# Skewing attention bias parts in the DRAM stores instead of in the DRAM loads

### What is the reference?

```
def _rp_bucket(N):
    rel = jnp.arange(N)[None, :] - jnp.arange(N)[:, None]
    half = NUM_BUCKETS // 2
    return (jnp.clip(rel, -half, half) + half).astype(jnp.int32)
...
attn = jnp.einsum('bhid,bhjd->bhij', q, k)
rp = _rp_bucket(N)
idx = rp[None, None]
qL = jnp.einsum('bhid,hdm->bhim', q, rpe_k_table)
attn = attn + jnp.take_along_axis(qL, idx, axis=-1)
kL = jnp.einsum('bhjd,hdm->bhjm', k * scale, rpe_q_table)
attn = attn + jnp.swapaxes(jnp.take_along_axis(kL, idx, axis=-1), 2, 3)
attn = jax.nn.softmax(attn, axis=-1)
out = jnp.einsum('bhij,bhjd->bhid', attn, v)
...
out = out + jnp.einsum('inbh,hnd->bhid', S, rpe_v_table)
```

### Which lines change?

Both skews move from the load to the store. The store of `dq_e` puts row p at 127 - p elements from the place of a plain row (the pitch is DROW - 1 = 1151 elements of 4 bytes), and the load of `dq_s` reads plain rows of 4096 bytes that start at element 64 of a pitch of 1152. The zeroed borders of `dq_d` are widened to match. `aj_d` gets a pitch of N + 1 = 1025 bf16 elements in its store, which starts at element 1, so that its rows begin at odd and even elements in turn; the load to `WT` has a pitch of N elements, starts at element 32 and takes 992 elements of each row instead of 1024. The number of transfers, their order, the waits and what every engine computes stay as they were.

```diff
-        aj_d = dram("aj_d", [2, 3, P, N], BF16)
+        aj_d = dram("aj_d", [2, 3, P * (N + 1) + 64], BF16)
...
-            sp.dma_start(dq_d[:, 0:64], Z[:, 0:64]).then_inc(zeros_out, 16)
-            sp.dma_start(dq_d[:, 64 + N:DROW], Z[:, 0:DROW - 64 - N]).then_inc(zeros_out, 16)
+            sp.dma_start(dq_d[:, 0:P], Z[:, 0:P]).then_inc(zeros_out, 16)
+            sp.dma_start(dq_d[:, N:DROW], Z[:, 0:DROW - N]).then_inc(zeros_out, 16)
...
+            APITCH = P * (N + 1) + 64
+
             def shear(p, part):
 
-                return rows(aj_d, (3 * p + part) * P * N + TILE - 1, [[N - 1, TILE], [TILE * N, 4], [1, N]])
+                return rows(aj_d, (3 * p + part) * APITCH + TILE, [[N, TILE], [TILE * (N + 1), 4], [1, N - TILE]])
...
-                        sp.dma_start(WTb[TILE * part:TILE * part + TILE, t % 3, :, :, :].rearrange("p s j n -> p s (j n)"),
+                        sp.dma_start(WTb[TILE * part:TILE * part + TILE, t % 3, :, :, :].rearrange("p s j n -> p s (j n)")[:, :, 0:N - TILE],
                                      shear(t % 2, part)).then_inc(wt_in[t % 3], 16)
...
-                    sp.dma_start(dq_d[:, 64:64 + N], dq_e[:, :]).then_inc(dq_out, 16)
+                    sp.dma_start(rows(dq_d, P - 1, [[DROW - 1, P], [1, N]]), dq_e[:, :]).then_inc(dq_out, 16)
                     sp.wait_ge(dq_out, 16 * (h + 5))
                     wait(sp, aj_parts, h + 3)
-                    sp.dma_start(dq_s[:, h % 2, :], rows(dq_d, 1, [[DROW + 1, P], [1, N]])).then_inc(dq_in, 16)
+                    sp.dma_start(dq_s[:, h % 2, :], dq_d[:, 64:64 + N]).then_inc(dq_in, 16)
...
-                    sp.dma_start(aj_d[t % 2].rearrange("n p x -> p n x"), ajp[:, t % 2, :, :, :].rearrange("p n j d -> p n (j d)")).then_inc(aj_out, 16)
+                    sp.dma_start(rows(aj_d, 3 * (t % 2) * APITCH + 1, [[N + 1, P], [APITCH, 3], [1, N]]),
+                                 ajp[:, t % 2, :, :, :].rearrange("p n j d -> p n (j d)")).then_inc(aj_out, 16)
```

### What did one profiled run look like?

The page is one execution under the profiler, slowest core; times in us unless marked ns, Lnnn a source line. Parts: engine busy times, 40 slices in busy tenths (PEclk is TensorE's granted clock), DMA queues, the critical chain, the costliest instruction groups (busy, mean ns, idle before and its releaser), DMA issues. The chain is left out here.

```text
span 1507.3 us, 67693 instructions
## 1 busy us (share of the span) xinstructions
PE 1327.1 (88%) x29626; PEld 913.8 (61%) x29626; DVE 1029.2 (68%) x2081; ACT 794.5 (53%) x1408; POOL 799.7 (53%) x1000
## 2 busy tenths in 40 slices
PE   2685599889999989988999999999999999999987
PEld 1352256666666666666678666766666666666656
DVE  7684478678778877878744566676666666767752
ACT  1342246556556656655631455665665565656544
POOL 3453535344444444445643366666666566666723
PEclk9898569999999999999965599999999799999979
DMA  4544566566666656665554467667666565776541
GB/s 98 139 142 140 176 197 204 177 191 189 188 184 192 189 179 185 190 192 178 182 174 127 129 186 198 184 193 196 188 197 190 161 189 150 199 203 184 147 105 58
DMA packets 167037, 258.84 MB, mean 172 GB/s; under 512 B 33965, under 2 KB 89382, under 8 KB 166743
## 3 DMA queue, kind: packets, MB, share of 16 engines
q1 hardware_dynamic: 155270, 247.68, 54.5%
q0 software_dynamic: 11472, 6.83, 3.5%
HBM read 144.35 MB, written 112.37 MB: 170 GB/s over the span
## 5 line engine op out<-in xcount | busy, mean ns | idle before, releaser
L1412 DVE TRANSPOSE_TENSOR_REDUCE tops<-PS 128x16 f32<-128x512 f32 x1024 | 706.5, 707 | 269.9 <-PE PS L715 248.1
L1102 ACT ACTIVATE PT<-PS 128x512 f32<-128x512 f32 x1024 | 585.9, 596 | 408.9 <-PE PS L715 404.5
L715 PE MATMUL PS<-Qs,Ks 73*32 73x512 bf16 (+29 forms) x11904 | 676.4, 327 | 69.1 <-issue 22.4
L715 PEld LDWEIGHTS PS<-Qs,Ks 73*32 73x32 bf16 (+1 forms) x11904 | 304.8, 99 | 260.2 <-ACT PT L1102 61.7
L715 PE MATMUL PS<-PT,Vst 128*9 128x256 f32 (+7 forms) x7552 | 338.6, 291 | 10.7 <-issue 10.1
L715 PE MATMUL PS<-WT,eye 96*32 96x96 bf16 (+2 forms) x4352 | 286.0, 209 | 4.6 <-issue 4.3
L634 POOL COPY WP<-PT 128x768 f32<-128x768 f32 x128 | 112.6, 879 | 279.0 <-ACT PT L1102 182.9
L715 PEld LDWEIGHTS PS<-PT,Vst 128*9 128x9 f32 x7552 | 187.1, 93 | 80.8 <-issue 17.9
L715 PEld LDWEIGHTS PS<-WT,eye 96*32 96x32 bf16 x4352 | 179.2, 101 | 32.0 <-issue 7.8
L669 POOL TENSOR_TENSOR dq_s<-dq_s,ajp 128x508 f32<-128x508 f32 x128 | 144.9, 1152 | 0.0
L675 POOL TENSOR_TENSOR ajp<-dq_s,ajp 128x1016 bf16<-128x1016 f32 x64 | 138.5, 2164 | 5.2
(11 more groups left out here) (200 smaller groups left out, 1162.0 us busy)
## 6 DMA issues: line engine op xcount, KB each, us to landing
aj_d<-ajp SPq DMA_DIRECT2D x64, 768.0 KB
WT<-aj_d SPq DMA_DIRECT2D x192, 256.0 KB, 4.2
dq_d<-dq_e SPq DMA_DIRECT2D x64, 512.0 KB
dq_s<-dq_d SPq DMA_DIRECT2D x64, 512.0 KB
TOE<-toe_d SPq DMA_DIRECT2D x32, 768.0 KB, 6.7
q_stack<-PT SPq DMA_DIRECT2D x24, 256.0 KB, 2.5
Qs<-q_stack SPq DMA_DIRECT2D x64, 96.0 KB
Ks<-k_stack SPq DMA_DIRECT2D x64, 96.0 KB
```

The lines of the kernel that those rows point to most:

```text
L715: return pe.matmul(o, l, r, start=start, stop=stop, skip_group_check=True)
L1102: act.activation(PT[:, TILE + N * J + 512 * half:TILE + N * J + 512 * half + 512], PS[:, 2 + u % 2, :], ACT.Exp).then_inc(s2_read, 1)
L1412: dve.tensor_reduce(tops[:, (h + 1) % 2, 16 * (s % 2):16 * (s % 2) + 16, s // 2], PS[:, s % 2, :].rearrange("p (c i) -> p c i", i=TILE), A ...
```

### How long did it take before?

| what | value |
|---|---|
| median of 3 runs | 1511.12 us |
| lowest and highest | 1493.65 and 1514.05 us |
| profiled execution, its own time | 1509.16 us |
| profiled execution, span | 1507.3 us |
| mean granted clock of TensorE | 0.911 |
| matmul busy | 1327.1 us, 88% of the span |
| VectorE, ScalarE, GpSimd busy | 68%, 53%, 53% |
| moved by DMA | 258.84 MB, 172 GB/s |

### What was expected?

The prediction took TensorE to bound the kernel, with DMA at about half of its engines' time. About 6 us from the rows of the maxima and perhaps 2 us from less crowding gave 1511 - 8 = 1503 us, range 1472 to 1532 us.

### What happened to the run time?

New time over old: 1.0315, so slower.

The changed kernel takes 1554.75 us (median of 4 runs, 1546.42 to 1559.22) against 1512.59 us for the kernel before on the same chip. The ratio is 1.0315, with a 95% interval of 1.0205 to 1.0426, so it is slower. The profiled execution took 1559.22 us with a span of 1557.4 us, which is 50.1 us above the span profiled before; the medians lie 42.2 us apart. Ratios leave out executions in a disturbed state and medians don't, so the two can stand a little apart.

A forecast was written before the change was run, and what follows sets the result against it.

The forecast's parts named there:

- What bounds the kernel: Where the change acts, TensorE was said to hold the kernel: matmuls fill 88% of the span, ScalarE waits 404.5 us.
- which store gets slower: In SyncE's queue, only the store of the distance products, waited for 3.8 us each in 64 waits, may get slower.
- a slack of 2.6 us in the queue: SyncE's queue waits 2.6 us each for parts of the maxima; a store longer by less than about that is swallowed.
- The gain of plain loads: Faster loads mostly free DMA time off the path; emptier engines give about 6 us plus perhaps 2 us.
- The rows of the maxima: TensorE's loads wait 19.1 us for their landing; emptier DMA engines could give back a third, about 6 us.
- The way to the other side: Distance-product stores at odd starts take twice as long, 7.6 us: 77 us at most, perhaps half, 1550 us; slower-by-over-2% chance 0.11.
- The sum: Whole kernel: 1511 - 8 = 1503 us, from about 6 us at the rows of the maxima and perhaps 2 us elsewhere.

### Why was the prediction wrong?

I forecast 1503 us in a range of 1472 to 1532 us; it took 1554.75 us, 3.15% more than before.

**The main cause.** The store of the bias parts to `aj_d` now has a row pitch of 2050 bytes for rows of 2048 bytes, so nearly every row ends in the block of 64 bytes in which the next one starts, and such a block is written in part by two rows. (Blocks of 64 bytes are my reading; the runs show only that gaps of 0 and 2 bytes are too small and one of 64 bytes is enough.) The store then lands 7.4 us after its issue instead of 5.8 us, and the small transfers behind it are late, among them the rows of the maxima, for which TensorE's matmuls wait 29.2 us instead of 16.0 us. With the same rows 64 bytes further apart, skew kept, the kernel took 1515.88 us against 1499.17 us before the change on that chip, and the loss falls from 3.15% to 1.2%. With rows that all start at the same place, 2 bytes off a multiple of 64, but touch, it took 1567.63 us against 1499.17 us, a loss of 4.6%. With rows that start at multiples of 64 bytes, 64 bytes apart, it took 1511.64 us against 1510.50 us. That the store's rows touch is thus shown as the cause of the loss. The path from the late store to TensorE is shown in part: the wait for the rows of the maxima makes up 13.2 us of the 26.2 us of added idle time, and for most of the rest the profile names no releaser.

**What bounds the kernel.** That TensorE holds it was right: ScalarE waits 36.8 us longer for it, while VectorE, ScalarE and GpSimd are busy as long as before. The added 50.1 us of the span are 26.2 us of idle time of TensorE and 23.9 us more of busy time at a lower clock.

**The step that failed: which store gets slower.** Two stores now start their rows off the multiples of 64 bytes (the grid), that of the distance products and that of the bias parts. I took only the first as the one at risk, because SyncE's queue visibly waits for it, priced a longer landing against a slack of 2.6 us in the queue, and put the second store at nothing without a reason. The wait for the first did not move (3.77 us before, 3.75 us after), and with that trip put back as before, so that only the trip of the bias parts stays changed, the kernel still took 1581.62 us against 1510.50 us. The rows of the distance products lie 508 bytes apart (a pitch of 4604 bytes for 4096), so no two of them touch. The store of the bias parts had no line among the large waits of the kernel before: SyncE's queue stood 1.5 us on it in the whole span, 6.2 us after the change, and 23.0 us where only this trip is changed. I took the small number for safety. A store that is hardly waited for can still hold up what is queued behind it. The slack was mis-sized as well: 2.6 us is the mean of the 52 waits that there were (137.1 us), which is 2.1 us over 64 iterations.

**The gain of plain loads.** I counted 8 us from emptier DMA engines. The load of WT takes 131 ns a packet in both kernels, though its rows are now 1984 bytes long and were 2048; that of the distance products takes 257 and 251 ns, and the share of the DMA engines rose from 54.5% to 55.3%. There was nothing to win. The section "How a descriptor splits into AXI transactions" in the page "DMA: Bandwidth & Descriptors" of the Trainium skill says that a read that does not start at a multiple of 256 bytes begins at the boundary below. For the rows of 4096 bytes of the distance products, which now start at such multiples, that would be 16 transactions instead of 17, an estimate of 6% fewer from that page; the trace shows 257 against 251 ns, about 2%, and no gain of time.

**The rows of the maxima.** I had seen that this small transfer is where DMA time reaches TensorE, and expected a wait of 19.1 us for weight loads to shrink by 6 us. The channel was right and the sign was wrong: it became 32.8 us, and for matmuls 16.0 us became 29.2 us.

**The way to the other side.** It named 1550 us, close to the measured time, by odd starts of the store of the distance products. The size was chance: neither that store nor odd starts are the cause. Rows of the bias parts that start 2 or 4 bytes off the grid with room between them took 1.0075 and 1.0055 of the time before, the second with an interval that includes 1.

**What the sum left out: the clock.** The sum held nothing for TensorE's clock, and the lower clock goes with 23.9 us of the 50.1 us. Matmuls of the changed kernel around 533 us (start, us, instruction, and in brackets the idle time before it and its releaser):

```profile
532.72 0.21 PE L718 MATMUL PS<-WT,eye 96*32 96x96 bf16 x3
534.69 0.41 PE L718 MATMUL PS<-Qs,Ks 73*32 73x512 bf16 x6 [1.76 <-DMA Qs<-mparts]
```

and the stretches around it (busy time of each engine, then the granted clock, DMA share and GB/s):

```profile
520.00:530.00 10.00, 9.12 (x265) 6.72 (x266) 8.93 (x18) 5.06 (x9) 2.40 (x6) 1.00 0.72 190
530.00:537.00 7.00, 4.90 (x93) 3.17 (x97) 3.60 (x7) 3.06 (x7) 5.04 (x7) 0.96 0.78 181
537.00:547.00 10.00, 10.00 (x163) 6.47 (x163) 5.42 (x11) 4.50 (x7) 2.33 (x2) 0.51 0.63 206
547.00:557.00 10.00, 10.00 (x289) 7.42 (x285) 8.29 (x17) 6.55 (x13) 2.98 (x7) 1.00 0.16 40
...
565.00:574.00 9.00, 7.21 (x194) 5.22 (x187) 7.54 (x16) 4.43 (x9) 1.26 (x5) 1.00 0.66 179
574.00:591.00 17.00, 17.00 (x257) 10.48 (x259) 7.83 (x17) 7.15 (x12) 7.82 (x9) 0.50 0.65 185
```

TensorE is busy 4.90 of 7 us, then runs 10 us at a clock of 0.51, the level of 1.2 GHz, in which it gets 163 matmuls done against 289 in the 10 us after. The longer fall from 574 us on, 17 us at 0.50, comes after a wait of 1.4 us for which the profile names no releaser. The stretch from 500 to 700 us in the kernel before:

```profile
500.00:700.00 200.00, 183.18 (x4783) 127.13 (x4782) 161.39 (x340) 121.60 (x217) 95.01 (x138) 1.00 0.62 185
```

and in the changed kernel:

```profile
500.00:700.00 200.00, 182.92 (x4348) 126.12 (x4351) 146.24 (x295) 109.94 (x195) 86.23 (x124) 0.90 0.60 166
```

In an equal busy time 4348 matmuls got done instead of 4783: nearly all that was lost in this stretch was lost in the clock. That the late rows of the maxima cause these falls is not shown. In one place their wait stands just ahead of a fall, in another an unnamed wait does, and the kernel before has such falls too, with a mean clock of 0.911. What the runs do show is that the clock goes with the touching rows. The median granted clock of the executions that the ratios count, all on one chip, was 0.926 in the kernel before, 0.915 in the skew with room between the rows and 0.898 in the rows that touch without skew. With the stacked queries and keys loaded first it was 0.926 without the change and 0.901 with it.

### What carries over to other kernels?

Before a skew is moved from a load to a store, look at the pitch of the store: a row length plus one element makes neighbouring rows write into one block, and the store finishes late though its packets look nearly the same. Keep the skew in the load, which cost nothing measurable here (131 ns a packet either way). If it has to be in the store, leave a gap of 64 bytes between the rows and take the pitch of the load accordingly; that still took 1515.88 us against 1499.17 us here. And judge a store not only by who waits for it, but by the small urgent transfer that is queued behind it. Look at the granted clock too: about half of what this change lost is busy time of TensorE at the lower clock.

### What did the runs show of the hardware that was not expected?

- Stores of rows of 2048 bytes that touch inside a block of 64 bytes: landed after 7.4 to 7.6 us (three kernels), against 6.1 to 6.2 us when they are off the grid but apart and 5.8 to 5.9 us on it. The mean packet is 92 to 100 ns against 87 to 89 ns, and at 24 packets for each of 16 engines that is 0.1 to 0.3 us, an estimate; so most of the lateness lies behind the packets' end. How large the block is was not tried: gaps of 0 and 2 bytes are too small and one of 64 bytes is enough to take most of the loss away. The gap was changed together with the pitch, so these runs can't tell a shared block from another effect of rows that are both off the grid and close together. That two partial writes of one block wait for each other in memory is my reading; the traces show the lateness and what it hangs on, not the mechanism. The section "Specifications" of the page "DMA: Bandwidth & Descriptors" of the Trainium skill names read-modify-write for transfers below 512 bytes. No row of this store is that short, so going by that size alone nothing would have changed; the measurement decides, and here partial blocks at the edges of long rows had a price.
- Rows read from DRAM at odd starts (a pitch of 2046 bytes) were as fast a packet as rows at multiples of 64 bytes, 131 ns both, though the first are 2048 bytes long and the second 1984.
- Loading the stacked queries and keys ahead of the store of the bias parts, a control here, made the kernel before 1.4% faster (0.9861, 0.9826 to 0.9896).
